# Fewer semaphore waits on Pool, a separately written last quarter, and a list of byte offsets in a gather-bound kernel

### Which function is being tuned?

```python
    indices = take_along_axis(all_idx, best_pos, axis=-1)      # (token, 8 heads, 8)
    w_down = w_down_embed[indices]
    w_up = w_up_embed[indices]
    x = einsum('nd,nhkd->nhk', q_tok, w_down)
    x = gelu(x)
    vals = x * softmax(best_s, axis=-1)
    out = einsum('nhk,nhkd->nd', vals, w_up)
```

### Which lines change?

- Pool: a quarter waits for one semaphore, not for two or three; the waits for `moved` go to TensorE, those for the indices and for TensorE to VectorE.
- Each gathered slot has a semaphore for the first eight gathers, and one for the others (in the last quarter one more for the last two).
- The list of single rows holds byte offsets, multiplied on VectorE, and SyncE addresses `rows` as bytes.
- The last quarter of the last pair is written apart: SyncE fetches its 28 moved rows from a list, VectorE and ScalarE take it in halves, and VectorE scales five of the rows.

```diff
+LATE = 2
+LAST_ON_ACT, LAST_ON_DVE = (8, 9, 10), ((11, 12), (13, 14, 15))
 @block.gpsimd
                 for k in range(NQ):
-                    if k % HQ == 0:
-                        pool.wait_ge(idx_ready[k // HQ].sem, idx_ready[k // HQ].at(pair, 1))
-                        pool.sem_inc(passed_pool, 1)
-                    pool.wait_ge(up_mm.sem, up_mm.at(pair, k - SLOTS + 1))
-                    pool.sem_inc(passed_pool, 1)
-                    pool.wait_ge(moved[k % SLOTS].sem, moved[k % SLOTS].at(pair, 2 * 16 * (k // SLOTS)))
+                    if k == 0:
+                        pool.wait_ge(idx_ready[0].sem, idx_ready[0].at(pair, 1))
+                    else:
+                        pool.wait_ge(up_mm.sem, up_mm.at(pair, k - SLOTS + 1))
                     pool.sem_inc(passed_pool, 1)
...
 SyncE, fetch
-                        sp.dma_start(to, rows[bass.ds(row, 1), :]).then_inc(fetched[j][(at + i) % 2].sem, 16)
+                        sp.dma_start(to.bitcast(U8), row_bytes[:, bass.ds(row, ROW_BYTES)]).then_inc(fetched[j][(at + i) % 2].sem, 16)
+            def fetch_last():
+                at, n = 3 * QK, gathers_of(NQ - 1)
+                sp.wait_ge(listed_last.sem, 32)
+                for half in range(2):
...
+                    for i, row in enumerate(rows_of):
+                        t = half * GC[1] + at + i
+                        sp.dma_start(moved_rows[t:t + 1, 1, :].bitcast(U8), row_bytes[:, bass.ds(row, ROW_BYTES)]
+                                     ).then_inc(fetched_last.sem, 16)
 SyncE, serve
                 fetches(pair, 1, (7,))
+                if is_last(pair):
+                    fetch_last()
                 store(pair, 0)
                 move(pair, HQ + 2)
...
-            move(PAIRS - 1, NQ - 1)
 TensorE, e_up
+                    if part == 1 and k % HQ < HQ - 1:
+                        pe.wait_ge(moved[k % SLOTS].sem, moved[k % SLOTS].at(pair, 2 * 16 * (k // SLOTS + 1)))
+                        pe.sem_inc(passed_pe, 1)
...
-            run(SCHEDULE["pe"], pieces(False), z=PAIRS - 1)
+            last_up(act_scaled_last, 1, range(HK))
+            last_up(dve_scaled_last, 1, LAST_ON_DVE[0])
+            last_up(act_scaled_last, 2, LAST_ON_ACT)
+            last_up(dve_scaled_last, 2, LAST_ON_DVE[1], end=up_mm)
+            e_back(1)(PAIRS - 1)
 ScalarE
-            run(SCHEDULE["act"], pieces(False), z=PAIRS - 1)
+            last_scaled(0, range(HK))
+            last_scaled(1, LAST_ON_ACT)
+            e_back(1)(PAIRS - 1)
 VectorE
-                        dve.tensor_copy(singles_idx[:, j, :], idxf[:, j, KPT - 2:KPT]).then_inc(singles_sb[j].sem, 1)
+                        dve.tensor_scalar(singles_idx[:, j, :], idxf[:, j, KPT - 2:KPT], float(ROW_BYTES), None, ALU.mult
+                                          ).then_inc(singles_sb[j].sem, 1)
 e_dots
-                    dve.wait_ge(gathered[k % SLOTS].sem,
-                                gathered[k % SLOTS].at(pair, 16 * gathered_by(k)))
+                    for h in range(part, len(parts_of(k)) if part == 1 else 1):
+                        arrived = gathered[k % SLOTS][h]
+                        if h == 2:
+                            dve.sem_inc(passed_dve, 1)
+                        dve.wait_ge(arrived.sem, arrived.at(pair, 16 * gathered_by(k, h)))
+            def last_quarter():
...
+                arrived(0)
+                gelu(0, dots(range(HK)))
+                values(0)
...
+                counted = dots(range(n, QK))
+                arrived(1)
+                counted += dots(range(HK, n - LATE))
+                arrived(2)
+                counted += dots(range(n - LATE, n))
+                gelu(1, counted)
+                values(1)
+                dve.wait_ge(val_last.sem, 2)
+                for rs in LAST_ON_DVE:
+                    for r in rs:
+                        row = row_of(k, r)[:, D:2 * D]
+                        last = dve.tensor_scalar(row, row, val[:, b, r:r + 1], None, ALU.mult)
+                    last.then_inc(dve_scaled_last.sem, 1)
```

More of the change, by code:

```diff
@@ L26 @@
 U32 = mybir.dt.uint32
+U8 = mybir.dt.uint8
 I32 = mybir.dt.int32
@@ L53 @@
 HK = QK // 2
+NQ, HQ = QUARTERS, QUARTERS // 2
+LATE = 2
+LAST_ON_ACT, LAST_ON_DVE = (8, 9, 10), ((11, 12), (13, 14, 15))
 LANES = 128
@@ L58 @@
 BATCH = 16
+ROW_BYTES = 2 * D * 4
 def gathers_of(k):
@@ L64, in gathers_of, with parts_of, gathered_by, is_last @@
     return min(QK, GC[j] - q * QK)
-def gathered_by(k):
-    return sum(gathers_of(i) for i in range(k % SLOTS, k + 1, SLOTS))
+def parts_of(k):
+    return [(0, HK), (HK, gathers_of(k) - LATE), (gathers_of(k) - LATE, gathers_of(k))] if k == NQ - 1 else [
+        (0, HK), (HK, gathers_of(k))]
+def gathered_by(k, part):
+    return sum(b - a for i in range(k % SLOTS, k + 1, SLOTS) for a, b in parts_of(i)[part:part + 1])
+def is_last(pair):
+    return isinstance(pair, int) and pair == PAIRS - 1
 A_STEPS, B_STEPS, E_STEPS = 45, 202, 158
@@ L282, in fusion_program @@
         singles = sb("singles", [1, 2, SINGLES], U32)
+        last_list = sb("last_list", [1, 2, QK], U32)
         wcur = sb("wcur", [S, 2, KPT])
@@ L295, in fusion_program @@
         idx_ps = ps[0:LANES, 5, 0:2 * GCOLS].rearrange("p (j c) -> p j c", j=2)
+        row_bytes = rows.bitcast(U8).rearrange("(a r) d -> a (r d)", a=1)
         def row_of(k, r):
@@ L371, in fusion_program @@
         idx_mm = signal("idx_mm", 2)
-        gathered = [signal(f"gathered{n}", 16 * gathered_by(n + SLOTS)) for n in range(SLOTS)]
+        gathered = [[signal(f"gathered{n}{h}", 16 * gathered_by(n + SLOTS, h))
+                     for h in range(len(parts_of(n + SLOTS)))] for n in range(SLOTS)]
+        listed_last, fetched_last = signal("listed_last", 0), signal("fetched_last", 0)
+        gu_last, gt_last, val_last = signal("gu_last", 0), signal("gt_last", 0), signal("val_last", 0)
+        act_scaled_last, dve_scaled_last = signal("act_scaled_last", 0), signal("dve_scaled_last", 0)
+        steps_last = signal("steps_last", 64)
         singles_sb = [signal(f"singles_sb{j}", 1) for j in range(2)]
@@ L394, in fusion_program @@
         block = ctx.enter_context(nc.Block())
-        NQ, HQ = QUARTERS, QUARTERS // 2
         def run(order, pieces, z=None, e=None, b=None, a=None):
@@ L426, in _ @@
                             bass.IndirectOffsetOnAxis(ap=idx[:, k // HQ, col:col + 1], axis=0),
-                        ).then_inc(gathered[k % SLOTS].sem, 16)
+                        ).then_inc(gathered[k % SLOTS][[a <= r < b for a, b in parts_of(k)].index(True)].sem, 16)
         @block.sync
@@ L453, in move @@
                     sp.sem_inc(passed_sp, 1)
-                sp.wait_ge(gathered[k % SLOTS].sem, gathered[k % SLOTS].at(pair, 16 * gathered_by(k)))
+                for h in range(len(parts_of(k))):
+                    arrived = gathered[k % SLOTS][h]
+                    sp.wait_ge(arrived.sem, arrived.at(pair, 16 * gathered_by(k, h)))
+                    sp.sem_inc(passed_sp, 1)
                 for half in range(2):
@@ L478, in fetch @@
                     _, rows_of = nc.values_load_multi_w_load_instructions(
-                        singles[0:1, j, at:at + BATCH], [mybir.EngineType.SP], min_val=0, max_val=NE * NE - 1,
-                        skip_runtime_bounds_check_because="the list holds row numbers made of two places below 128")
+                        singles[0:1, j, at:at + BATCH], [mybir.EngineType.SP], min_val=0,
+                        max_val=(NE * NE - 1) * ROW_BYTES,
+                        skip_runtime_bounds_check_because="the list holds row numbers made of two places below 128, times the bytes of a row")
                     for i, row in enumerate(rows_of):
@@ L483, in fetch, with enlist_last @@
                               else moved_rows[2 * GC[j] + at + i - S:2 * GC[j] + at + i - S + 1, j, :])
-                        sp.dma_start(to, rows[bass.ds(row, 1), :]).then_inc(fetched[j][(at + i) % 2].sem, 16)
+                        sp.dma_start(to.bitcast(U8), row_bytes[:, bass.ds(row, ROW_BYTES)]).then_inc(fetched[j][(at + i) % 2].sem, 16)
+            def enlist_last():
+                at, n = 3 * QK, gathers_of(NQ - 1)
+                with nc.allow_non_contiguous_dma(reason="one index of a token to one place of the list"):
+                    for half in range(2):
+                        first = half * GC[1] + at
+                        sp.dma_start(last_list[0:1, half, 0:n], singles_idx[first:first + n, 1, 1:2]
+                                     ).then_inc(listed_last.sem, 16)
+            def fetch_last():
+                at, n = 3 * QK, gathers_of(NQ - 1)
+                sp.wait_ge(listed_last.sem, 32)
+                for half in range(2):
+                    _, rows_of = nc.values_load_multi_w_load_instructions(
+                        last_list[0:1, half, 0:n], [mybir.EngineType.SP], min_val=0,
+                        max_val=(NE * NE - 1) * ROW_BYTES,
```

(80 more changed lines are left out.)

### What does the profiler show before the change?

How to read it: one execution, slowest core, us unless ns; L and a number is a source line. 1 busy time by engine, 2 the same in 40 slices (tenths; PEclk the granted TensorE clock), 3 DMA queues, 4 the chain that set the end, 5 groups by cost and what they waited for, 6 DMA issues and landing times.

```text
span 2686.0 us, 57726 instructions
## 1 busy us (share of the span) xinstructions
PE 1678.8 (63%) x10784; PEld 1399.8 (52%) x10784; DVE 1850.2 (69%) x10659; ACT 1120.6 (42%) x3507; POOL 1890.2 (70%) x1988
## 2 busy tenths in 40 slices
PE   5948486684857667474766757485665748564312
PEld 4737365574746546464655646464554646454202
DVE  3567786768778676877867687786768778674622
ACT  1305435262543525253453535345363534444313
POOL 0037777777777777777777777777777777777775
PEclk8859687776869788796977868697887879776655
DMA  3014343434334333433333343343333333333332
GB/s 126 1 48 114 105 115 111 114 110 116 109 110 115 111 113 110 115 109 111 114 110 114 110 115 109 111 115 110 114 109 115 110 110 109 110 108 111 109 110 83
DMA packets 126563, 286.72 MB, mean 107 GB/s; under 512 B 45392, under 2 KB 59952, under 8 KB 126000
## 3 DMA queue, kind: packets, MB, share of 16 engines
q0 software_dynamic: 95232, 260.17, 33.8%
q1 hardware_dynamic: 30880, 23.46, 2.9%
q10 hardware_dynamic: 144, 0.39, 0.0%
HBM read 277.72 MB, written 2.06 MB: 104 GB/s over the span
## 4 chain that ended last, share of the span: by engine, by line
POOL 46%; issue 23%; DVE 14%; SPq 8%; PE 5%; DMA 2%; ACT 1%; DVEq 0%; POOLq 0%; ACTq 0%
POOL s_ring L424 46%; SPq L484 5%; PE ps L555 4%; DVE s_h L1206 3%; DVE s_ring L1369 3%; SPq L478 1%; DMA s_ring<-rows,s_idx 1%; DVE s_i L1247 1%; SPq L456 1%; DVE s_s L1236 1%; DVE s_stats L1064 1%; PE ps L840 1%; DMA s_moved_rows<-s_ring 0%; DMA s_singles<-s_singles_idx 0%; ACT s_prob L930 0%
## 5 line engine op out<-in xcount | busy, mean ns | idle before, releaser
L424 POOL DMA_INDIRECT s_ring<-rows,s_idx x1984 | 1890.0, 953 | 777.2 <-issue 770.4
L1011 ACT ACTIVATE s_ring<-s_ring,s_val 126x128 f32<-126x128 f32 x1984 | 601.0, 399 | 193.4 <-DVE s_val L1392 193.3
L1369 DVE CUSTOM_DVE_ANT_0 s_ring<-s_ring,ps 126x128 f32<-126x128 f32 x1984 | 428.5, 282 | 352.4 <-DMA s_ring<-rows,s_idx 272.9
L840 PE MATMUL ps<-s_w_tok,s_ring 126*128 126x126 f32 x1984 | 337.7, 330 | 364.8 <-ACT s_ring L1011 347.9
L840 PEld LDWEIGHTS ps<-s_w_tok,s_ring 126*128 126x128 f32 x1984 | 288.0, 175 | 392.9 <-ACT s_ring L1011 357.9
L555 PE MATMUL ps<-s_w_moe,s_hidT 128*126 128x128 f32 x2048 | 290.2, 287 | 75.0 <-DVEq L1212 51.4
L1206 DVE SCALAR_TENSOR_TENSOR s_h<-ps,s_wmoe,s_h 126x128 f32<-126x128 f32 x1024 | 287.6, 343 | 66.7 <-PE ps L555 36.9
L555 PEld LDWEIGHTS ps<-s_w_moe,s_hidT 128*126 128x126 f32 x2048 | 271.4, 199 | 114.4 <-ACT s_hidT L965 65.8
L555 PE MATMUL ps<-s_hnTB,s_w_moe 128*128 128x252 f32 x1024 | 295.6, 416 | 0.0
L965 ACT ACTIVATE s_hidT<-ps 128x504 f32<-128x504 f32 x256 | 148.1, 584 | 260.0 <-PE ps L555 257.3
L555 PEld LDWEIGHTS ps<-s_hnTB,s_w_moe 128*128 128x128 f32 x1024 | 191.9, 209 | 26.1 <-issue 10.4
(11 more groups left out here) (152 smaller groups left out, 2392.7 us busy)
## 6 DMA issues: line engine op xcount, KB each, us to landing
s_single_rows<-rows SPq DMA_DIRECT2D x4032, 1.0 KB
s_ring<-rows,s_idx POOLq DMA_INDIRECT x1984
s_patches<-patches SPq DMA_DIRECT2D x16, 294.0 KB
s_w_moe<-pack_moe SPq DMA_DIRECT2D x1, 4128.0 KB, 15.7
s_moved_rows<-s_ring SPq DMA_DIRECT2D x192, 16.0 KB
out<-s_y SPq DMA_DIRECT2D x32, 63.0 KB
s_h<-txt SPq DMA_DIRECT2D x16, 77.0 KB
s_w_pk<-pack_pk SPq DMA_DIRECT2D x1, 1127.0 KB, 18.5
```

The source lines that it names most:

```text
L424: pool.indirect_dma_start(ring[:, k % SLOTS, r, :], None, rows, bass.IndirectOffsetOnAxis(ap=idx[:, k // HQ, col:col + 1], axis=0),).then_ ...
L840: last = pe.matmul(ps[0:D, 7, j * S:(j + 1) * S], row_of(k, r)[:, D:2 * D], ident[0:S, 0:S], start=k % HQ == 0 and r == 0, stop=k % HQ == ...
L1011: last = act.activation(row, row, ACT.Copy, scale=val[:, k % 2, r:r + 1])
L1369: dve.tensor_tensor_reduce(out=row, in0=row, in1=qcur[:, k // HQ, :], scale=1.0, scalar=0.0, op0=ALU.mult, op1=ALU.add, accum_out=xd[:, b, ...
```

### How fast was the old version?

| | |
|---|---|
| median of 3 runs | 2685.35 us (2683.08 to 2686.88) |
| profiled execution, its own time | 2687.77 us |
| profiled execution, span | 2686.0 us |
| Pool busy | 1890.2 us (70%), 1,984 gathers |
| VectorE busy | 1850.2 us (69%) |
| TensorE busy | 1678.8 us (63%) |
| ScalarE busy | 1120.6 us (42%) |
| software DMA queue (Pool's gathers) | 95,232 packets, 33.8% of 16 engines |
| hardware DMA queue (SyncE's) | 30,880 packets, 2.9% |

### Did it help?

Run time stayed within half a per cent, down by 0.31%.

The changed kernel takes 2676.18 us (median of 8 runs, 2673.62 to 2679.06); the kernel before, over 8 runs beside it, 2683.61 us. The ratio is 0.9969, with a 95% interval of 0.996 to 0.9978: 7 to 8 us faster. In a later comparison the same two kernels had medians of 2678.5 and 2683.14 us, a ratio of 0.9976 (0.9966 to 0.9985). The ratio is not the quotient of the two medians, so the two give slightly different gains.

What follows compares the result with a forecast made beforehand. Pool's queue of gathers, and its end, was taken to bound the kernel. Terms of 3.4, 1.2, 3.5 and 1.0 us made 9.1, less 0.3 for hand-overs: 2685.35 - 8.8 = 2676.5 us, between 2671 and 2682.

Steps and rivals of the forecast that it cites:

- Pool bounds the kernel, and its waits cost nothing there: On Pool's queue of 1,984 gathers: each gather begins after the same 0.30 us, so waits taken off gain zero.
- The same waits on TensorE cost nothing: Waits given to TensorE ask for transfers SyncE issued 15 us or more before they are needed, so they cost nothing.
- The move of the spare tokens behind the last gather, 3.4 us: After the last gather: two extra tokens come early from the list, sparing SyncE's issue and transfer, about 3.4 us.
- Six dot products fewer, 1.2 us: On VectorE after the last gather: two dot products instead of eight, at about 0.21 us each, 1.2 us gained.
- Fewer scalings behind the last value, 3.5 us: At the end: sixteen scalings in 4.8 us become three on ScalarE beside five on VectorE, about 1.3 us.
- fewer additions on TensorE, 1.0 us: TensorE's last group at the end shrinks from eight rows in 1.96 us to three, 1.0 us gained.
- 0.3 us lost in hand-overs: At the end: hand-overs between engines take some 0.3 us off the 9.1 us gain.
- SyncE's row costs 0.45 us, the 28 extra rows 13 us, and the move of the quarter before slips to 2659 us: On SyncE near the end: extra row transfers delay the previous quarter's move, just ahead of where the last quarter needs it.
- The strongest way to end slower: On SyncE's list: byte-addressed rows taking 0.1 us more overrun its slack, about 2780 us; chance of slower 0.05.
- Nothing changes in the body: Ahead of the last gather: waits taken off Pool or put on TensorE change nothing, given as zero.

### Why was the prediction right in its time and its main cause, and where steps missed?

The main cause of the measured outcome is the stretch from the start of the last gather to the end: in the traces it fell from 19.3 to 10.3 us, 9.0 us, while the 1,984 gathers ahead of it took as long as before (2494.9 us on average over four traces of the kernel before, 2495.3 over six with the new last quarter). With the rest of the change and the old last quarter the ratio was 0.9996 (0.9987 to 1.0005) and the stretch 19.4 us; with the last quarter alone the stretch was 10.4 us, and the ratio 0.9984 and 0.9985 in two comparisons, both intervals clear of 1.

The chain of the kernel before, behind its last gather and the move, had these steps in it (start us, us, what):

```profile
2672.81 0.29 DVE s_ring L1369
...
2675.89 1.32 ACT s_ring L1011 x5
...
2680.73 1.96 PE ps L840 x8
```

- *Pool bounds the kernel, and its waits cost nothing there.* Held. The gap before a gather is 0.30 us with one wait as with three, and Pool's stretch did not change beyond its scatter.
- *The same waits on TensorE cost nothing.* Held: in the trace of the changed kernel TensorE waits for no transfer of moved rows.
- *The move of the spare tokens behind the last gather, 3.4 us.* Held: with the move put back into the changed kernel the stretch grew by 3.1 us; by the two chains it was 3.4 us (VectorE began 3.42 us after the landing, and now begins 0.02 us after it).
- *Six dot products fewer, 1.2 us.* Held: from VectorE's first dot product to the end of the last, 1.8 us became 0.5.
- *Fewer scalings behind the last value, 3.5 us, and fewer additions on TensorE, 1.0 us.* The sum held, the split did not. From the first scaling to TensorE's last group it was 4.84 us (2675.89 to 2680.73) and is 0.53 (2671.39 to 2671.92), so 4.3 us went there. TensorE's last group was forecast as three rows; it still runs as eight, in 2.04 us where it took 1.96, and so gained nothing, but it starts after two scaled rows. Together that is 4.2 us against 4.5 forecast. Of them, the sharing of the eight scalings between ScalarE and VectorE, with TensorE taking rows as they come, is worth 2.0 us: with all eight on ScalarE the stretch was 12.3 us. The rest comes from the first eight rows, which are scaled while the last gathers are still coming; that part was read from the chains and not run by itself.
- *0.3 us lost in hand-overs, so 8.8 us in all.* The terms above add up to 8.9 us and the stretch shrank by 9.0, so no such loss shows.
- *SyncE's row costs 0.45 us, the 28 extra rows 13 us, and the move of the quarter before slips to 2659 us.* This step missed. With byte offsets the register operation on each row disappears, a row costs 0.35 to 0.37 us, the 28 rows took 10.18 us, and the move was issued at 2652.61 us. It lay off the path at the end, so the forecast time did not suffer.
- *The strongest way to end slower: a row that costs 0.1 us more, over 136 transfers a pair, to 2780 us.* The row's price went the other way by as much. The count was wrong too: the traces of both kernels have 4,096 row transfers of the list in 16 pairs, 256 a pair, so at 0.1 us each SyncE would have had 26 us more work a pair, not 14.
- *Nothing changes in the body.* This was put at zero and is not quite zero. In all four traces of the kernel before, Pool stood for 3.1 to 3.2 us ahead of the seventh quarter of the first pair (about 291 us), and for 3.6 to 3.7 us with the last quarter alone; in all five traces that had the byte offsets and the moved waits no gap was over 0.3 us. The lines before the gap tell why. Single lines of the timelines of SyncE, VectorE, TensorE and Pool before:

```profile
274.37 1.70 SPq L456 DMA_DIRECT2D s_moved_rows<-s_ring  x2
277.82 0.29 DVE L1369 CUSTOM_DVE_ANT_0 s_ring<-s_ring,ps 126x128 f32<-126x128 f32 x1 [11.32 <-DMA s_moved_rows<-s_ring]
282.60 0.68 PE L560 MATMUL ps<-s_w_tok,s_o 126*128 126x126 f32 x2 [12.46 <-DVE s_o L1153]
286.64 3.62 PE L840 MATMUL ps<-s_w_tok,s_ring 126*128 126x126 f32 x16
...
291.16 0.95 POOL L424 DMA_INDIRECT s_ring<-rows,s_idx  x1 [3.06 <-PE ps L840]
```

and after:

```profile
262.62 1.70 SPq L480 DMA_DIRECT2D s_moved_rows<-s_ring  x2
268.85 0.29 DVE L1466 CUSTOM_DVE_ANT_0 s_ring<-s_ring,ps 126x128 f32<-126x128 f32 x1 [0.56 <-issue]
274.77 0.68 PE L611 MATMUL ps<-s_w_tok,s_o 126*128 126x126 f32 x2 [0.81 <-DVE s_o L1235]
278.80 3.62 PE L895 MATMUL ps<-s_w_tok,s_ring 126*128 126x126 f32 x16
```

SyncE was late with the move of the fourth quarter, and VectorE waited 11.32 us for it with that quarter's dot products. Behind them in VectorE's order stands an attention result of the next pair (`s_o`), for which TensorE waited 12.46 us, and TensorE adds the third quarter only after it: 7.8 us later than it does now (286.64 against 278.80). So Pool found its slot still in use. With the quicker list SyncE issues that move 11.8 us earlier. That the list did it and not the moved waits is read from these lines; the two were not run apart. The gaps after the first gather add up to 3.0 us less in each of these five traces (604 against 607 us), yet Pool's stretch is not shorter in the four of them with the new last quarter, because the gathers themselves were busy for 1891.3 to 1892.8 us there, against 1885.3 to 1890.0 in the kernel before. Why is not known; within the kernel before alone that sum varies by 4.7 us. In the fifth, with the old last quarter, it was 1889.0 us, and the stretch 2492.5.

What stays open is the size. The traces put the gain at 9.0 us. Run times put it lower: the averages of all runs are 2683.8 us before (49 runs), 2678.8 with the last quarter alone (22 runs), 2682.6 with everything but the last quarter (11 runs) and 2676.8 with the whole change (18 runs). By these the last quarter is worth about 5 of 7 us, and the rest of the change 1 to 2; that the rest helps at all is not shown, as its own interval holds zero, but the vanished gap is of that size. Why the last quarter alone gains 5 us by time where its stretch is 9 us shorter is not known: neither the start nor the stretch of the gathers in eleven traces holds the difference, though the four traced executions of the kernel before were 3 us slower than its median, so some of it may be in which executions were traced.

That the forecast of 2676.5 us met the measured 2676.18 within 0.3 us is partly luck. It was counted down from 2685.35 us, the median of three runs; the eight runs beside the changed kernel gave 2683.61, and 8.8 us off that would be 2674.8. The gain was 7.4 us by the medians of the first comparison and 4.6 by those of the second.

The landing of the last gather is not touched by any of this: it came 2.69 us after the start of Pool's instruction before and 2.70 us after it now. The Trainium skill, in "DMA: Bandwidth & Descriptors", section "Anatomy of one DMA — SWDGE (gpsimd) path", puts the fixed part of a transfer issued by Pool at about 2.0 us and adds the bytes over 436 GB/s, an estimate of 2.3 us for 128 rows of 1 KB; the 2.7 us of this trace, counted from the start of Pool's 0.95 us instruction, are 0.4 us more. No run here changed the size of a gather, so the split into a fixed part and bytes is not shown.

### What carries over to other kernels?

When one queue is busy from its first to its last item at a fixed beat, waits taken off it are worth nothing where they were already met (the gap here stayed 0.30 us); count what runs after its last item, and pull forward everything that doesn't need that item (19.3 to 10.3 us here). Test the split by undoing each part and reading the same stretch in each trace: it repeated within 0.4 us in traces of one kernel and so showed parts of 3.1 and 2.0 us from one trace each, where the times of whole runs of one kernel scattered by 5 to 9 us. But hold the sum of such parts against the run times as well: here they gave back less than the stretch had promised. And follow a gap of the bound queue back through the engines: here a helper's list, two engines away, was its beginning.

### What did the runs show of the hardware?

- A row transfer of SyncE addressed through a register cost 0.45 us when the register held a row number and 0.35 to 0.37 us when it held the byte offset. The register operation that is gone took 37 ns; the other 45 to 65 ns of the saving have no line of their own.
- The first gather began at 166.3 to 173.6 us in eleven traces. In two traces of one kernel (the last quarter alone) it began at 168.9 and 173.6 us; the stretch from 100 to 140 us had a mean granted clock of 0.87 in the one and 0.82 in the other, that from 140 to 165 us 0.70 and 0.64, all of them mixtures of the levels of 2.4 GHz (1.0) and 1.2 GHz (0.5). The columns are the stretch, its us, the busy us of TensorE, its weight loads, VectorE, ScalarE and Pool, the granted clock, the DMA share and GB/s:

```profile
100.00:140.00 40.00, 33.21 (x253) 27.82 (x251) 16.63 (x49) 17.36 (x51) 0.00 (x0) 0.87 0.00 1
140.00:165.00 25.00, 12.64 (x86) 10.32 (x86) 16.53 (x93) 3.67 (x9) 0.00 (x0) 0.70 0.00 0
```

```profile
100.00:140.00 40.00, 33.81 (x244) 29.49 (x243) 15.48 (x44) 16.93 (x50) 0.00 (x0) 0.82 0.00 1
140.00:165.00 25.00, 16.77 (x94) 12.93 (x94) 12.83 (x76) 4.08 (x10) 0.00 (x0) 0.64 0.00 0
```

Over all eleven traces the start and the granted clock of the last of these stretches go together: 0.69 to 0.70 where the first gather began by 170.3 us, 0.66 to 0.67 from 171.6 to 172.2 us, 0.64 from 173.3 us on. Which of them causes the other no run here shows, as the engines' work in a fixed stretch also shifts with the start. The start moved by up to 7 us between traces, nearly as much as the whole change gains.
